# Turning projected tokens by transposing DMAs in place of TensorE, in a transformer kernel on one NeuronCore

## Chip, core and metric

The kernel runs on one NeuronCore of a Trainium2 chip. The metric is the device time of one execution in microseconds (us). The core has a matrix engine (TensorE, PE; its weight loads are listed as PEld), three engines for elementwise work (VectorE or DVE, ScalarE or ACT, GpSimd or POOL), a fifth that mostly issues DMAs (SyncE or SP), and 16 DMA engines. Engines run their own instruction streams and meet at semaphores.

## What is computed

Four sublayers over x of shape (4, 256, 256), each behind a layernorm and added to x: an fp8-quantised product with the context, a ternary-weight gated FFN, 8-bit cross attention with 16 heads, and grouped attention followed by a mixture of 16 experts, top 4. Only the attention of the last one is touched:

```python
h = _rms(x, ln_w)                                   # 4 batches of 256 tokens, D = 256
q = (h @ wq).reshape(B, S, NHEADS, HEAD_DIM)        # 32 heads of 64
k = (h @ wk).reshape(B, S, KVHEADS, HEAD_DIM)       # 8 heads of 64
v = (h @ wv).reshape(B, S, KVHEADS, HEAD_DIM)
q, k = _rope(q, k)
scores = jnp.einsum('bqhd,bkhd->bhqk', q, k) / np.float32(np.sqrt(HEAD_DIM))   # k repeated 4 times
scores = jnp.where(causal[None, None], scores, jnp.float32(-1e+30))
attn = jax.nn.softmax(scores, -1)
o = jnp.einsum('bhqk,bkhd->bqhd', attn, v).reshape(B, S, NHEADS * HEAD_DIM)
x = x + o @ wo
```

## The kernel before

Everything is written as one program for each engine, with semaphores by hand. Grouped attention lies between the cross attention and the experts, from about 342 to 641 us of the profiled span.

**Units.** It is done in `UNITS` = 64 units, 16 for each of the 4 batches: one of 8 groups of 4 query heads (with their shared key head) and one tile of 128 query tokens. An even unit has the first tile (128 keys), an odd one the second (256 keys). All engines walk the same loop `for i in range(UNITS + 3)` as a software pipeline. In step i TensorE does, in this order: `a_turn(i - 2)` (transposes of the probabilities, L1940, fp32), `a_score(i)` (L1923 to L1925: high part, causal mask, low part), a projection if one is due (`project`, six matmuls of 128x512 in `products`, L1756), a turn of tokens if one is due, `a_values(i - 2)` (L1957), `out_projection(i - 3)` (L1973). In an even step a turn comes ahead of the projection, in an odd step behind it. VectorE reads out the probabilities (L1459), takes reciprocals of the row sums (L1463), the low part of the output (L1467), the row maxima (L1452) and ropes projected tokens (L1431 to L1434). ScalarE does the four exponentials of a unit (L1021), the second half of the probabilities (L1006) and the high parts of outputs (L1012). GpSimd adds the two halves of a rope (L789), normalises the probabilities (`normalise`, L795), and takes the low part of roped tokens (`token_lo`, L783); beside these it cuts three experts' weights into high and low parts, one of three steps (L730 and L732, or L747) every fourth unit, nine in all.

**Projected tokens.** Each projection (`SIDE`, 12 for a batch) makes 128 tokens x 512 columns: queries of 8 heads, keys, or values. `SIDE` carries the unit in which it is due: the last four query tiles of a batch in its own units 0, 1, 2 and 4, and those of the next batch in units 5 and 6 (keys), 8 and 9 (values), 10, 12, 13 and 14 (first four query tiles). After roping, ScalarE writes the high fp16 part (`token_hi`, L990 and L996) and GpSimd the low part beside it, so that a query tile is 128 tokens x 8 heads x (64 high, 64 low); `q2` has room for four such tiles. Keys are held in two forms, `ka` (high, high) and `kb2` (low, zero).

**Turns.** The scores need tokens along the free dimension, so each of these tiles is turned: 8 blocks of 128 x 128 in fp16. There are 48 turns (`TURNS`): for each batch two for each of two key tiles and one for each of eight query tiles. The first six come before unit 0, on two banks of PSUM. The other 42 are done in a unit of their own, all on bank 4: `turn_tokens(r)` makes eight TensorE transposes (L1901) once the low part is there, the previous turn on the bank is read out and the second half of the probabilities, which shares the bank, is read; then `turned_tokens(r)` copies the bank (128x1024 fp16) into `qt`, `kat` or `kbt`: ScalarE for turns of odd units (L1000), VectorE for those of even units (L1446). Turns lie in units 2, 3, 5, 7 (own batch), 8 to 11 (next batch's keys), 13, 14, 15 and 17 (next batch's first queries). A score waits for the read-outs of its queries and keys.

**SyncE.** During attention its queue holds only the loads of the last two of the in-place experts (three DMAs of 256 KB each, `load_expert`, L565), each behind a wait for GpSimd's cuts, and then, behind the last projection, the fetching of stored experts (`expert_home`, L630).

Of the kernel before, what the change touches and what calls it, by code (L numbers as in the profile page):

```python
# [94 lines left out]
def turns_in_order():  # L95

    order = [(0, 0, -1, 4, "act"), (0, 1, -1, 3, "vec"), (1, 0, -1, 4, "act"), (1, 1, -1, 3, "vec"),
             (2, 0, -1, 4, "act"), (3, 0, -1, 3, "vec")]
    at = {(3, 0): 2, (3, 1): 3, (4, 0): 5, (4, 1): 7, (1, 0): 13, (1, 1): 14, (2, 0): 15, (2, 1): 17}
    keys = {(0, 0): 8, (0, 1): 9, (1, 0): 10, (1, 1): 11}  # L100
    later = []
    for n, (b, c, t, _) in enumerate(SIDE):
        if n < 4 or c == VAL:
            continue
        if c == KEY:
            later += [(n, h, (b - 1) * AU + keys[t, h]) for h in range(2)]
        else:
            later.append((n, 0, t if n < 8 else (b - 1 if c < 3 else b) * AU + at[c, t]))
    later.sort(key=lambda r: r[2])
    return order + [(n, h, u, 4, "act" if u % 2 else "vec") for n, h, u in later]  # L110


TURNS = turns_in_order()


def build(nc, a, out):
    top = ExitStack()
    with top:
# [307 lines left out]
        v_ready = sem("v_ready")  # L426
        tok_transposed = sem("tok_transposed")
        qt_act = sem("qt_act")
        qt_vec = sem("qt_vec")
        a_scores = sem("a_scores")  # L430
        a_max = sem("a_max")
# [76 lines left out]
        def turn_target(r):  # L508
            n, half = TURNS[r][:2]
            b, c, t, _ = SIDE[n]  # L510
            rows = slice(t * P, (t + 1) * P)
            if c == KEY:
                return (kbt if half else kat)[b % 2][:, :, rows]
            return qt[:, c * 8 - 8:c * 8, rows]

        def turns_at(u):
            return [r for r, x in enumerate(TURNS) if x[2] == u]

# [69 lines left out]
        def _(sp):  # L588
# [42 lines left out]

            for i in range(2):
                sp.wait_ge(e_kept[i], 16 * len(range(i, STORED, 2)))
            for n in range(STORED + 1, NE):
                sp.wait_ge(e_cut_ready, n)
                load_expert(sp, a, n)
            sp.wait_ge(proj, 12 * B)
            for e in range(4):
                expert_home(e)
# [210 lines left out]
        def _(act):  # L850
# [126 lines left out]
            def token_hi(n):  # L977
                b, c, t, _ = SIDE[n]
                if c == VAL:
                    act.wait_ge(proj, n + 1)  # L980
                    nc.scalar.activation(av[b % 2][:, t, :], ps[:, SIDE_BANK[n], :], ACT.Copy, scale=1.0 / WS)\
                        .then_inc(v_ready, 1)
                    return
                m = ROPES.index(n)
                y = yb[:, m % 2, :].rearrange("p (h d) -> p h d", d=HD)
                if c == KEY:
                    if b:
                        act.wait_ge(tok_transposed, turn_of(SIDE.index([g for g in SIDE if g[:3] == (b - 1, c, t)][0]), 1) + 1)
                    act.wait_ge(roped, m + 1)
                    nc.scalar.activation(ka[t][:, :, :, :], y.unsqueeze(2).broadcast_to([P, NG, 2, HD]), ACT.Copy)\  # L990
                        .then_inc(tok_hi, 1)
                else:
                    if QS.index(n) >= QRING:
                        act.wait_ge(tok_transposed, turn_of(QS[QS.index(n) - QRING]) + 1)
                    act.wait_ge(roped, m + 1)
                    nc.scalar.activation(half_heads(n)[:, :, 0, :], y, ACT.Copy).then_inc(tok_hi, 1)  # L996

# [33 lines left out]
            for i in range(UNITS + 3):  # L1031
                if i >= 3:
                    output_hi(i - 3)
                if 2 <= i < UNITS + 2 and i % 2:
                    pt_second(i - 2)
                for n in sides_at(i - 1) if i else []:
                    token_hi(n)
                for r in turns_at(i - 1) if i else []:
                    if TURNS[r][4] == "act":
                        turned_tokens(r)  # L1040
                if i < UNITS:
                    exponentials(i)

# [43 lines left out]
        def _(vec):  # L1087
# [398 lines left out]
            for i in range(UNITS + 3):  # L1486
                if 2 <= i < UNITS + 2:
                    pt_first(i - 2)
                if 1 <= i <= UNITS:
                    row_reciprocal(i - 1)  # L1490
                if i >= 3:
                    output_lo(i - 3)
                if i < UNITS:
                    score_max(i)
                if i > AU and i % AU == 3:
                    add_attention(i // AU - 1)
                for r in turns_at(i):
                    if TURNS[r][4] == "vec":
                        turned_tokens(r)
                for n in sides_at(i):  # L1500
                    if n in ROPES:
                        rope(n)
                if i == UNITS:
                    nc.vector.tensor_tensor(x[:, 0:T - TB, :], x[:, 0:T - TB, :], xn[:, 0:T - TB, :], ALU.add)
# [143 lines left out]
        def _(pe):  # L1648
# [241 lines left out]
            def turn_tokens(r):  # L1890
                n, half, _, bank, _ = TURNS[r]
                b, c, t, _ = SIDE[n]
                pe.wait_ge(tok_split, ropes_to(n))
                past = [q for q in range(r) if TURNS[q][3] == bank]
                if past:
                    pe.wait_ge(*read_out(past[-1]))
                if TURNS[r][2] > 2:
                    pe.wait_ge(a_pt2, (TURNS[r][2] - 1) // 2)
                for h in range(8):
                    src = (kb2 if half else ka)[t][:, h, :, :] if c == KEY else half_heads(n)[:, h, :, :]  # L1900
                    last = nc.tensor.transpose(ps_h[:, bank, h * P:(h + 1) * P], src.rearrange("p m d -> p (m d)"),  # L1901
                                               ident_h[:, :])
                last.then_inc(tok_transposed, 1)
# [4 lines left out]
            def a_score(u):  # L1908
                b, g, t = u // AU, u % AU // TB, u % TB
                L = (t + 1) * P  # L1910
                if u < 2:
                    pe.wait_ge(v_ready, 2)
                if u >= 2:
                    pe.wait_ge(a_exp, GH * (u - 1))
                if g == 0:
                    for half in range(2):
                        pe.wait_ge(*read_out(turn_of(place(b, KEY, t), half)))
                if g % 2 == 0:
                    pe.wait_ge(*read_out(turn_of(place(b, 1 + g // 2, t))))
                for h in range(GH):  # L1920
                    q = qt[:, g * GH + h, t * P:(t + 1) * P]
                    dst = head_scores(u, h)
                    mm(dst, q, kat[b % 2][:, g, 0:L], start=True, stop=False)  # L1923
                    mm(dst[:, t * P:L], ident_bf[:, :], causal[:, :], start=False, stop=False)  # L1924
                    last = mm(dst, q, kbt[b % 2][:, g, 0:L], start=False, stop=True)  # L1925
                last.then_inc(a_scores, 1)

            def a_turn(u):
                t = u % TB
                pe.wait_ge(a_norm, u + 1)  # L1930
                if u:
                    pe.wait_ge(a_pt, u)
                if t:
                    if u > 1:
                        pe.wait_ge(a_pt2, u // 2)
                    past = [r for r in range(len(TURNS)) if TURNS[r][3] == 4 and TURNS[r][2] < u + 2]
                    pe.wait_ge(*read_out(past[-1]))
                for k in range(t + 1):
                    for h in range(GH):
                        last = nc.tensor.transpose(ps[:, 3 + k, h * P:(h + 1) * P], ap_[u % 3][:, h, k * P:(k + 1) * P],  # L1940
                                                   ident[:, :])
                last.then_inc(a_pt_trans, 1)
# [38 lines left out]
            for i in range(UNITS + 3):  # L1981
                if 2 <= i < UNITS + 2:
                    a_turn(i - 2)
                if i < UNITS:
                    a_score(i)
                if i % 2 == 0:
                    for r in turns_at(i):
                        turn_tokens(r)
                for n in sides_at(i):
                    project(n)  # L1990
                if i % 2:
                    for r in turns_at(i):
                        turn_tokens(r)
                if 2 <= i < UNITS + 2:
                    a_values(i - 2)
                if i >= 3:
                    out_projection(i - 3)
# [162 lines left out]
```

## Time and profile before

| | |
|---|---|
| median of 3 runs | 829.93 us (827.43 to 830.5) |
| the profiled execution | 836.31 us, span 834.5 us |
| TensorE busy | 627.2 us (75% of the span) |
| VectorE, ScalarE, GpSimd busy | 566.4, 458.6, 463.4 us |
| grouped attention | about 342 to 641 us of the span |
| DMA, whole span | 67.00 MB, mean 80 GB/s |

The profile lists one execution. A page gives shares of busy time, the chain of work that ended last, and the costliest groups of instructions; other views give the same for a stretch, a line of the code or an engine. Busy spans of matmuls overlap in the pipeline, so that the chain, which counts only what a step adds, is shorter than the spans. "issue" is time in which an engine waited for nothing that the profile shows. The granted clock is a share of TensorE's full 2.4 GHz.

### The profile page before, as it was taken

What the parts mean: (1) busy time and instruction counts of PE and PEld (TensorE: products, weight loads), DVE (VectorE), ACT (ScalarE), POOL (GpSimd) and SP (SyncE); (2) the same over time, 40 slices, a digit from 0 to 9 for tenths busy, and PEclk for the clock granted to TensorE, in tenths of its full rate; (3) what the DMA queues carried; (4) which work ended last, traced back from release to release, by engine and by line L of the source; (5) the groups of instructions that cost most, each with busy time, mean ns of one, the idle gap of its engine ahead of it and who ended that gap; (6) DMA issues with size and microseconds to landing.
All of it is one profiled execution on the core that took longest, in us unless ns stands there. A gap on an engine that the chain in (4) does not pass through costs nothing.

```text
span 834.5 us, 16768 instructions
## 1 busy us (share of the span) xinstructions
PE 627.2 (75%) x5869; PEld 452.5 (54%) x5869; DVE 566.4 (68%) x1434; ACT 458.6 (55%) x1241; POOL 463.4 (56%) x424
## 2 busy tenths in 40 slices
PE   0326997278878647599899999999987349999960
PEld 0113666256656434477677777777776226666640
DVE  5999558777898788665667576666655674555535
ACT  4823432167877612566667676776765207776640
POOL 1041752178798812475778587756633326777740
PEclk9757988579999978899999999999999759999995
DMA  9400121225734600000100100000300823333427
GB/s 292 175 1 1 59 94 38 89 74 156 219 121 149 231 0 1 1 1 2 39 1 2 39 1 2 2 1 2 153 1 1 339 81 93 104 108 109 107 75 249
DMA packets 39115, 67.00 MB, mean 80 GB/s; under 512 B 5056, under 2 KB 31424, under 8 KB 38528
## 3 DMA queue, kind: packets, MB, share of 16 engines
q1 hardware_dynamic: 34528, 53.31, 19.1%
q0 software_dynamic: 4512, 12.71, 5.2%
q8 instruction: 44, 0.72, 0.4%
q14 instruction: 31, 0.25, 0.1%
HBM read 47.46 MB, written 18.55 MB: 79 GB/s over the span
## 4 chain that ended last, share of the span: by engine, by line
PE 57%; DVE 22%; issue 7%; ACT 6%; POOL 4%; DMA 3%; SPq 1%; POOLq 0%; DVEq 0%; ACTq 0%
PE ps L1756 10%; PE ps L2053 7%; PE ps L1957 5%; PE ps L1973 5%; PE ps L1940 5%; PE ps L2076 3%; PE ps L1901 2%; PE ps L1701 2%; PE ps L1723 2%; PE ps L1813 2%; ACT arena L937 2%; PE ps L1683 2%; PE ps L1925 2%; PE ps L1923 2%; DVE tiny L1452 1%
## 5 line engine op out<-in xcount | busy, mean ns | idle before, releaser
L795 POOL TENSOR_TENSOR arena<-arena,tiny 128x512 f32<-128x512 f32 x64 | 94.0, 1468 | 78.7 <-DVE tiny L1463 78.7
L1021 ACT ACTIVATE arena<-ps,tiny 128x128 f32<-128x128 f32 (+1 forms) x256 | 104.2, 420 | 40.7 <-DVE tiny L1452 40.5
L1459 DVE COPY arena<-ps 128x512 f32<-128x512 f32 x64 | 44.2, 691 | 85.4 <-PE ps L1940 85.4
L2053 PE MATMUL ps<-arena 128*128 (+1 forms) x282 | 70.0, 385 | 1.8 <-issue 0.7
L1756 PE MATMUL ps<-arena,xt_hi 128*128 128x512 f16 (+1 forms) x224 | 63.5, 369 | 3.6 <-DVE xt_lo L1241 3.0
L830 POOL DMA_INDIRECT arena<-h_store,arena x47 | 46.2, 982 | 33.2 <-DVE arena L1585 19.2
L1957 PE MATMUL ps<-arena 128*64 128x128 f32 x768 | 57.0, 284 | 8.3 <-DVE arena L1467 8.3
L1452 DVE TENSOR_REDUCE tiny<-ps 128x4 f32<-128x512 f32 x64 | 60.9, 952 | 1.2 <-PE ps L1925 0.9
L1599 DVE SCALAR_TENSOR_TENSOR ps<-ps,arena 128x256 f32<-128x256 f32 x47 | 20.3, 433 | 57.3 <-ACT arena L1076 57.3
L836 POOL DMA_INDIRECT y_store<-arena x47 | 46.5, 990 | 22.0 <-issue 11.3
L1923 PE MATMUL ps<-arena 128*128 128x128 f16 (+1 forms) x256 | 58.4, 247 | 0.2 <-ACT arena L1000 0.2
L1925 PE MATMUL ps<-arena 128*128 128x128 f16 (+1 forms) x256 | 58.5, 247 | 0.0
L937 ACT ACTIVATE arena<-arena 128x256 f32<-128x256 f32 x128 | 54.6, 505 | 2.9 <-DVE arena L1358 2.7
L789 POOL TENSOR_TENSOR arena<-arena 128x512 f32<-128x512 f32 x34 | 43.2, 1270 | 23.0 <-DVE arena L1434 22.9
L1957 PEld LDWEIGHTS ps<-arena 128*64 128x64 f32 x768 | 41.5, 138 | 24.9 <-issue 13.3
L1973 PE MATMUL ps<-arena 128*128 128x256 f16 x384 | 53.3, 275 | 2.0 <-DVE xn L1474 1.8
L1940 PE MATMUL ps<-ident,arena 128*128 128x128 f32 x384 | 53.3, 275 | 0.5 <-POOL arena L795 0.4
L783 POOL TENSOR_TENSOR arena<-arena 128x512 f16<-128x512 f32 x36 | 41.7, 1159 | 21.2 <-ACT arena L990 11.8
L1021 ACT ACTIVATION_READ_ACCUMULATOR arena<-ps,tiny 128x1 f32 x256 | 52.1, 204 | 0.0
L1924 PE MATMUL ps<-causal,ident_bf 128*128 128x128 bf16 x256 | 51.6, 220 | 0.0
L1683 PE MATMUL ps<-ident,work 128*128 128x128 f32 x64 | 14.6, 423 | 43.0 <-DVE work L1136 26.0
L1358 DVE CUSTOM_DVE_ANT_0 arena<-ps,arena 128x256 f32<-128x256 f32 x128 | 46.6, 420 | 0.1
(293 smaller groups left out, 1815.7 us busy)
## 6 DMA issues: line engine op xcount, KB each, us to landing
e_store<-arena SPq DMA_DIRECT2D x13, 768.0 KB, 4.3
arena<-e_store SPq DMA_DIRECT2D x13, 768.0 KB, 8.4
work<-w_dram SPq DMA_DIRECT2D x27, 256.0 KB, 4.6
xn<-w_dram SPq DMA_DIRECT2D x21, 256.0 KB, 4.6
arena<-w_gate_up_t_dram SPq DMA_DIRECT2D x2, 1024.0 KB, 8.8
arena<-wq_dram SPq DMA_DIRECT2D x2, 1024.0 KB, 7.7
arena<-wo_dram SPq DMA_DIRECT2D x2, 1024.0 KB, 5.5
work<-y_store SPq DMA_DIRECT2D x8, 256.0 KB, 5.2
```

What stands on the lines that cost most here:

```text
L795: nc.gpsimd.tensor_tensor(p, p, arec[:, u % 4, :].unsqueeze(2).broadcast_to([P, GH, L]), ALU.mult)\
L937: nc.scalar.activation(xp[:, i % 2, h, :], masked[:, i % 2, h, :], ACT.Exp, bias=xnm[:, i % 4, h:h + 1], scale=-1.0).then_inc(x_exp, 1)
L1021: nc.scalar.activation(ap_[u % 3][:, h, 0:L], head_scores(u, h), ACT.Exp, bias=anm[:, u % 4, h:h + 1], accum_out=asum[:, u % 4, h:h + 1]). ...
L1452: nc.vector.tensor_reduce(anm[:, u % 4, :].rearrange("p (m h) -> p m h", m=u % TB + 1), scores, AX.X, ALU.max, negate=True).then_inc(a_max, 1)
L1756: last = mm(dst, l, r, start=(n == 0), stop=(n == 3 * len(pairs) - 1))
L1923: mm(dst, q, kat[b % 2][:, g, 0:L], start=True, stop=False)
L1924: mm(dst[:, t * P:L], ident_bf[:, :], causal[:, :], start=False, stop=False)
L1925: last = mm(dst, q, kbt[b % 2][:, g, 0:L], start=False, stop=True)
L1940: last = nc.tensor.transpose(ps[:, 3 + k, h * P:(h + 1) * P], ap_[u % 3][:, h, k * P:(k + 1) * P], ident[:, :])
L1957: last = mm(ps[half * HD:(half + 1) * HD, 5, pair * P:(pair + 1) * P], av[b % 2][:, k, g * HD:(g + 1) * HD], apt[:, u % 2, k, h * P:(h + 1 ...
L1973: last = mm(ps[:, 6, t * D:(t + 1) * D], l, r[:, g * 2 + o, :], start=first, stop=final)
L2053: last = mm(ps[:, 2 + i % 2, :], xg[:, i % 2, x_half * KB + k, :], weights(hidden_weights(slot, w_half, k), i), start=(n == 0), stop=(n == 5))
```

## The change

The six turns before unit 0 stay. The 42 later ones are no longer done by TensorE and a read-out: SyncE issues for each a transposing DMA from the token tile in SBUF to `qt`, `kat` or `kbt` in SBUF. It waits for the low part of the tokens, for the turn four before it (a ring of four semaphores) and for the scores of the batch before that still read the target. Scores, and ScalarE's writing of high parts over older tiles, wait for the DMAs' semaphores. The two late loads of experts stand between the turns in SyncE's queue, each ahead of the first turn whose old unit lies above 14 and 26.

```diff
-    return order + [(n, h, u, 4, "act" if u % 2 else "vec") for n, h, u in later]
+    return order + [(n, h, u, None, "dma") for n, h, u in later]
+FIRST_TURNS = sum(r[2] < 0 for r in TURNS)
+TURN_RING = 4
+        qt_moved = [sem(f"qt_moved{i}") for i in range(TURN_RING)]
+        def moved(r):
+            return qt_moved[r % TURN_RING], 16 * len(range(FIRST_TURNS + (r - FIRST_TURNS) % TURN_RING, r + 1, TURN_RING))
+        def qt_there(r):
+            return read_out(r) if r < FIRST_TURNS else moved(r)
+        def source_free(r):
+            return (tok_transposed, r + 1) if r < FIRST_TURNS else moved(r)
@@ SyncE
-            for n in range(STORED + 1, NE):
-                sp.wait_ge(e_cut_ready, n)
-                load_expert(sp, a, n)
+            def turn_by_dma(r):
+                n, half, _, _, _ = TURNS[r]
+                b, c, t, _ = SIDE[n]
+                sp.wait_ge(tok_split, ropes_to(n))
+                if r >= FIRST_TURNS + TURN_RING:
+                    sp.wait_ge(*moved(r - TURN_RING))
+                if c == KEY:
+                    if b >= 2:
+                        sp.wait_ge(a_scores, (b - 1) * AU)
+                    src = (kb2 if half else ka)[t]
+                else:
+                    if b:
+                        sp.wait_ge(a_scores, (b - 1) * AU + (2 * c - 1) * TB + t + 1)
+                    src = half_heads(n)
+                sp.dma_start_transpose(turn_target(r), src.rearrange("p h m d -> p (h m d)"))\
+                    .then_inc(qt_moved[r % TURN_RING], 16)
+            more = STORED + 1
+            for r in range(FIRST_TURNS, len(TURNS)):
+                if more < NE and TURNS[r][2] > 12 * (more - STORED) + 2:
+                    sp.wait_ge(e_cut_ready, more)
+                    load_expert(sp, a, more)
+                    more += 1
+                turn_by_dma(r)
@@ ScalarE
-                        act.wait_ge(tok_transposed, turn_of(SIDE.index([g for g in SIDE if g[:3] == (b - 1, c, t)][0]), 1) + 1)
+                        act.wait_ge(*source_free(turn_of(SIDE.index([g for g in SIDE if g[:3] == (b - 1, c, t)][0]))))
+                        act.wait_ge(*source_free(turn_of(SIDE.index([g for g in SIDE if g[:3] == (b - 1, c, t)][0]), 1)))
-                        act.wait_ge(tok_transposed, turn_of(QS[QS.index(n) - QRING]) + 1)
+                        act.wait_ge(*source_free(turn_of(QS[QS.index(n) - QRING])))
-                for r in turns_at(i - 1) if i else []:
-                    if TURNS[r][4] == "act":
-                        turned_tokens(r)
@@ VectorE
-                for r in turns_at(i):
-                    if TURNS[r][4] == "vec":
-                        turned_tokens(r)
@@ TensorE
-                        pe.wait_ge(*read_out(turn_of(place(b, KEY, t), half)))
+                        pe.wait_ge(*qt_there(turn_of(place(b, KEY, t), half)))
-                    pe.wait_ge(*read_out(turn_of(place(b, 1 + g // 2, t))))
+                    pe.wait_ge(*qt_there(turn_of(place(b, 1 + g // 2, t))))
-                    past = [r for r in range(len(TURNS)) if TURNS[r][3] == 4 and TURNS[r][2] < u + 2]
+                    past = [r for r in range(FIRST_TURNS) if TURNS[r][3] == 4]
-                if i % 2 == 0:
-                    for r in turns_at(i):
-                        turn_tokens(r)
-                if i % 2:
-                    for r in turns_at(i):
-                        turn_tokens(r)
```

## Rows read from the trace of the kernel before

**Rows 1.** The page: busy us (share) xinstructions by engine; chain by engine

```profile
PE 627.2 (75%) x5869; PEld 452.5 (54%) x5869; DVE 566.4 (68%) x1434; ACT 458.6 (55%) x1241; POOL 463.4 (56%) x424
...
PE 57%; DVE 22%; issue 7%; ACT 6%; POOL 4%; DMA 3%; SPq 1%; POOLq 0%; DVEq 0%; ACTq 0%
```

**Rows 2.** Timeline of TensorE, 4 of 10 late turns: start, us, what, [idle before <-releaser]

```profile
354.34 0.61 PE L1901 MATMUL ps<-ident_h,arena 128*128 128x128 f16 x8 [2.74 <-ACT arena L1000]
...
412.51 0.61 PE L1901 MATMUL ps<-ident_h,arena 128*128 128x128 f16 x8 [2.24 <-issue]
...
536.69 0.61 PE L1901 MATMUL ps<-ident_h,arena 128*128 128x128 f16 x8 [1.02 <-issue]
...
584.79 0.61 PE L1901 MATMUL ps<-ident_h,arena 128*128 128x128 f16 x8 [1.14 <-issue]
```

**Rows 3.** Timeline of all engines around one such turn, 458.7 to 464

```profile
459.48 1.04 ACT L1000 ACTIVATE arena<-ps 128x1024 f16<-128x1024 f16 x1
...
459.67 1.89 POOL L795 TENSOR_TENSOR arena<-arena,tiny 128x1024 f32<-128x1024 f32 x1 [1.32 <-DVE tiny L1463]
...
460.62 0.61 PE L1901 MATMUL ps<-ident_h,arena 128*128 128x128 f16 x8 [1.18 <-issue]
...
461.52 3.10 POOL L747 TENSOR_TENSOR arena<-work,arena 128x1536 f16<-128x1536 f32 x1
...
463.71 0.49 PE L1940 MATMUL ps<-ident,arena 128*128 128x128 f32 x3
```

**Rows 4.** Windows, two batches: length, busy us (instructions) by engine, clock, DMA share, GB/s

```profile
385.00:461.00 76.00, 70.65 (x728) 54.52 (x726) 49.22 (x101) 50.48 (x166) 53.44 (x44) 0.98 0.04 12
461.00:537.00 76.00, 71.74 (x747) 55.07 (x744) 49.81 (x102) 51.90 (x173) 56.73 (x45) 1.00 0.04 12
```

**Rows 5.** Chain in order of time, 440 to 475: start, us, what

```profile
456.11 0.45 PE ps L1901 x8
...
459.45 1.18 issue
```

**Rows 6.** Waits of TensorE, 342 to 592: us in total, times, longest

```profile
PE ps L1901 <- issue: 11.4, 9, 2.2
PE ps L1901 <- ACT arena L1000: 2.7, 1, 2.7
PE ps L1973 <- DVE xn L1474: 1.2, 2, 0.6
```

**Rows 7.** Chain in order of time, last units, one round of two units

```profile
607.99 1.56 ACT arena L1021 x7
...
611.85 1.09 PE ps L1940 x8
...
615.69 1.56 ACT arena L1021 x7
```

**Rows 8.** Windows behind the two long holes (clock third from last)

```profile
354.30:357.30 3.00, 2.96 (x18) 1.49 (x20) 0.99 (x2) 1.29 (x8) 1.23 (x2) 0.68 0.00 0
...
414.00:417.00 3.00, 3.00 (x16) 1.44 (x15) 1.35 (x3) 0.38 (x1) 0.26 (x1) 0.53 0.02 5
```

**Rows 9.** The read-outs by line, first six turns included: ns min/median/max, first to last

```profile
L1000 ACT ACTIVATE arena<-ps x31: 1004/1043/1057, 335.7 to 609.7; 128x1024 f16<-128x1024 f16 x31
...
L1446 DVE COPY arena<-ps x17: 679/691/693, 338.5 to 585.4; 128x1024 f16<-128x1024 f16 x17
```

**Rows 10.** DMA inside attention, 342 to 592: queue, packets, MB, share; issues

```profile
q1 hardware_dynamic: 1632, 1.57, 2.0%
...
work<-w_dram SPq DMA_DIRECT2D x6, 256.0 KB, 3.2
```

**Rows 11.** Chain in order of time, where attention and the experts' first matmul stand

```profile
640.88 3.15 DVE x L1504
...
687.25 2.57 PE ps L2053 x6
```

**Rows 12.** The page: the hardware queue over the whole span

```profile
q1 hardware_dynamic: 34528, 53.31, 19.1%
```

**Rows 13.** Timeline of GpSimd: the first split query tiles of the 42

```profile
342.87 2.27 POOL L783 TENSOR_TENSOR arena<-arena 128x512 f16<-128x512 f32 x2 [6.80 <-ACT arena L996]
```

More of the change, by code:

```diff
@@ L1896, in turn_tokens @@
                     pe.wait_ge(*read_out(past[-1]))
-                if TURNS[r][2] > 2:
-                    pe.wait_ge(a_pt2, (TURNS[r][2] - 1) // 2)
                 for h in range(8):
```

## Prediction

> **What bounds the kernel now.** I read the shares of the page first: TensorE is busy for 75% of the span, and 57% of the chain that ended last runs over its matmuls, so it is the engine to ask about first [rows 1]. The change touches only grouped attention, which lies from about 342 to 641 us. There the windows by batch decide. The same turn of two following batches starts at 460.62 and 536.69, so a batch takes 76 us [rows 2, 3]. In such a stretch TensorE is busy 70.7 and 71.7 us at a granted clock of 0.98 and 1.00 (its upper level, 2.4 GHz), while VectorE has 49 to 50, ScalarE 50 to 52 and GpSimd 53 to 57 us [rows 4]. The chain in order of time says the same: matmul groups in the order of the program with nothing between them, and one hole of 1.18 us, which ends at a turn [rows 5]. The sum of TensorE's waits names that hole: of all its waits, those before the turning matmuls (L1901) are 11.4 + 2.7 us, and nothing else is above 1.2 us [rows 6]. So TensorE's time and the wait ahead of the turns set the pace, up to the last units, where nothing is projected any more and the chain runs in a ring over several engines [rows 7].
>
> **What goes from TensorE.** A turn is eight transposes. In the chain they move the end by 0.45 us, not the 0.61 that the pipelined span shows [rows 5]. 42 turns x 0.45 = **18.9 us**. All lie on the path: 12 of them come in each batch of 16 units, so 5.4 us of 76.
>
> **The stalls at the turns.** Ten turns begin late, by 2.74, 2.24 and eight times 1.02 to 1.23 us, together 14.1 us (2.7 + 11.4 of the sum of waits) [rows 2, 6]. The timeline at one of them shows why: all turns use bank 4; ScalarE begins reading the bank's last turn at 459.48 and needs 1.04 us, since it had the four exponentials of the unit ahead; the next turn starts at 460.62 [rows 3]. Such a turn stands in an even unit ahead of the projection, which waits for nothing late. Without turn and bank the projection starts at once. I take the whole **14.1 us** as gone and count below what is late next. After the two long holes the granted clock is 0.68 and 0.53 for 3 us (a mixture of the upper and the lower level) [rows 8]; 3 x 0.32 + 3 x 0.47 = 2.4 us were lost to it. The first hole won't close wholly, as normalising there was late too, so I take 1.5 of 2.4.
>
> **What goes elsewhere.** ScalarE loses read-outs of 1.04 us and VectorE of 0.69 us, some 20 each [rows 9]. Neither is on the chain in the dense part, so nothing is counted, but it is what makes room for the faster pace. SyncE's two late loads of experts come behind the turns in its queue: the one that was asked for in unit 12 now comes in 14 at the latest, lands in 3.2 us [rows 10] and is wanted by GpSimd in unit 16; the other is asked for in unit 24 as before, and the turns behind it, which now wait for it too, are wanted in 33. Nothing for either. The four stored experts that SyncE fetches behind the last turn come a unit or two later and are wanted at 687, over 70 us after the last turn was read (609.7) [rows 9, 11]: nothing.
>
> **What is late next.** The chain of VectorE's reciprocal, GpSimd normalising (459.67 for 1.89 us, so to 461.56), TensorE's transposes of the probabilities (463.71) has 2.15 us of slack [rows 3]. Turn and hole take 1.63 of it away: 0.5 us remain. GpSimd has more to do in that queue: with 53 to 57 us of work in a batch that would now take 76 - 5.4 - 3.5 = 67 us it is 80 to 85% full, and a cut of an expert's weights sits in its queue for up to 3.10 us [rows 3, 4]. Nine such cuts, and the four beginnings of a batch where six of seven units rope, are where new waits will come. I take 0.5 us for each of the nine and 1 us for each beginning, **8 us**; at best 2 (only the first beginning), at worst 18 (every turn's 0.45 us is waited for again).
>
> **What a transposing DMA costs.** No row shows one, so it is bounded. It moves 128 x 1024 halfwords, 256 KB. From below: the hardware queue moved 53.31 MB in 19.1% of the span, 334 GB/s while busy, so 0.8 us [rows 12]. By packets: that queue's took 0.191 x 16 x 834.5 / 34528 = 74 ns each, the loads inside attention 0.020 x 16 x 250 / 1632 = 49 ns [rows 10, 12]. If a packet carries 128 halfwords (one token's of one head) there are 1024, 64 for each engine: 3.1 to 4.7 us. If it carries 16 halfwords, 32 bytes, there are 8192, 512 for each engine: 25 us. I take 3.1 to 4.7, since the nearest row, 256 KB alone on the queue inside attention, lands in 3.2 us [rows 10].
>
> Whether this is hidden is a matter of two bounds. Latency: the turn with the least room is that of the second tile's first queries, projected in unit 12, split by GpSimd in 13 and read in 17, so 3 units of 76/16 = 4.75 us, 14 us; four may be in flight. Throughput: 12 turns a batch, so SyncE's queue must do one in 76/12 = 6.3 us to keep today's pace, 67/12 = 5.6 us for the new one. At 3.1 to 4.7 both hold, and the waits for the target (scores of the batch before) and the source ring (four query tiles back) were satisfied 5 units earlier. Nothing on ScalarE or TensorE then waits for a DMA: cost 0. If the cover is gone, the whole queue sets the time (rival A).
>
> **Sum.** 18.9 + 14.1 + 1.5 - 8 = 26.5 us. The profiled execution took 836.3 us (span 834.5), so it would take 809.8; the median of the runs is 829.93, which gives **803.4 us**. With the ends of the late waits and the clock: 796 to 815.
>
> **Rival A, the transposes are the bound.** If one takes more than 6.3 us and the queue does them one after the other, TensorE waits for queries and keys in every batch. At 74 ns a packet and 64 halfwords in each, it is 9.4 us: 42 of them from 345 us, when the first query tile is split [rows 13], end at 740, and 30 us follow from the last read-out to the end of attention (610.7 to 641, [rows 9, 11]), so 770 in place of 641: +129, **959 us**. At 8 us each it is 901. For it: pieces of the destination are short by nature (a column of the source), and the price by bytes tells nothing of them. Against: it takes packets smaller than the runs of 128 halfwords that a block of the source and a row of the target both offer. It ends on the slower side from 6.3 us on. Waiting of over 2 us would bring lower clock too, as after the two holes [rows 8].
>
> The Trainium skill (VectorE: DVE Perf Modes, section The three transpose paths) puts a DMA transpose of 128x128 bf16 at 1309 ns against 390 ns on TensorE. By it eight blocks, if they add up, are 10.5 us, which is this rival; if most of the 1309 ns is a fixed part, they don't. The trace's TensorE takes 0.45 us for all eight, pipelined [rows 5]. Another of its pages speaks the other way (Advanced Engine Details and Errata, section X-Bar Transpose): such DMAs as fast as plain ones, 350 to 400 GB/s, which would be 0.7 us for 256 KB and leave nothing of this rival. No row here shows a transpose, so neither enters the sum.
>
> **Rival B, another ring takes over early.** The last units show a ring of ScalarE's exponentials, VectorE and TensorE that takes 7.7 us for two units [rows 7]. With ropes and splits in VectorE's and GpSimd's queues it may come near today's 9.5 us for two (76/8). Then about two thirds of the 34.5 us that go come back as waits for GpSimd or VectorE: gain 12, **818 us**. For it: only 0.5 us of slack at the place above. Against: VectorE and ScalarE lose read-outs just there, and 67 us a batch still stands above the ring's 62 (8 x 7.7).
>
> **Rival C, nothing to be seen.** Transposes at just about 6 us: the turns come just in time, holes move from the bank to the landing: 828 us.
>
> **Chances.** Of the way from 0.8 to 25 us, taken by factors, ln(25/6.3) / ln(25/0.8) = 0.40 lies above the deciding 6.3; the nearest rows (3.1 to 4.7) lie below, so A gets 0.26. C, a narrow band, gets 0.05. Of the rest the forecast takes 0.56 and B 0.13, as B needs most of the freed time to be waited for again. A measurement of this kernel tells about 0.5% (4 us) from no change. Forecast and B are faster by more than that: 0.69; C is 0.05; A 0.26. The range must take in the near part of A (up to 8 us each): 794 to 900; the forecast's own is 796 to 815.
>
> **What would show it.** Right: no L1901 in the units after the first, no hole before the projections of even units, batches of 67 to 69 us between the same matmuls, transposing issues landing in 3 to 6 us, waits before L1940 for GpSimd's L795 of some us in total. Wrong: issues that land in over 20 us or one every 6 us and more, TensorE waiting before the scores (L1923) for a DMA, ScalarE's splitting waiting for one, a lower granted clock in the batches. If batches remain at 73 us or more with TensorE waiting for GpSimd, B is right.

## The result

| | before | after |
|---|---|---|
| median | 829.51 us (10 runs, 827.43 to 833.17) | 797.22 us (9 runs, 795.95 to 802.01) |
| ratio | | 0.9614, 95% interval 0.9593 to 0.9634 |
| grouped attention | 312.9 us | 281.0 us |
| one batch of 16 units | 75.9 us | 67.5 us |

The change takes 32.3 us off the median; 26.5 were forecast. Attention here and below runs from the first causal-mask matmul to the first fp32 transpose of the layernorm behind it (342.48 to 655.33 before, 336.23 to 617.19 after): 31.9 us less, which is all of the gain. The two profiled executions are further apart, 836.3 and 797.3 us. The other 6 us stand ahead of attention, in code that is the same: the profiled execution of the kernel before was itself 6.8 us above the median of its runs, and the granted clock from 60 to 100 us was 0.81 in the one and 0.91 in the other (0.80 in the kernel with all 48 turns below, which has the change too). I don't count them as the change's.

### The profile page after: what moved, and what is told of

Read it like the earlier page. It is cut to its first block, busy times and chain, and to the rows that moved or that the text cites. A ratio compares the mean times of both kernels' runs of the same rounds, so it can differ in the third digit from the quotient of the medians.

```text
span 795.4 us, 16092 instructions
## 1 busy us (share of the span) xinstructions
PE 598.1 (75%) x5533; PEld 428.6 (54%) x5533; DVE 556.3 (70%) x1420; ACT 432.2 (54%) x1213; POOL 465.1 (58%) x424
## 4 chain that ended last, share of the span: by engine, by line
PE 51%; DVE 24%; POOL 8%; issue 6%; ACT 6%; DMA 3%; SPq 1%; POOLq 0%; DVEq 0%; ACTq 0%
PE ps L1787 10%; PE ps L2076 8%; PE ps L2002 5%; PE ps L1986 5%; PE ps L1969 5%; PE ps L2099 3%; PE ps L1844 2%; PE ps L1754 2%; ACT arena L973 2%; PE ps L1714 2%; DVE arena L1493 2%; POOL arena L831 2%; DVE tiny L1486 2%; ACT arena L1058 1%; PE ps L2051 1%
## 5 line engine op out<-in xcount | busy, mean ns | idle before, releaser
L831 POOL TENSOR_TENSOR arena<-arena,tiny 128x512 f32<-128x512 f32 x64 | 93.8, 1466 | 62.9 <-DVE tiny L1497 62.7
L1493 DVE COPY arena<-ps 128x512 f32<-128x512 f32 x64 | 44.2, 691 | 75.4 <-PE ps L1969 75.4
L1986 PEld LDWEIGHTS ps<-arena 128*64 128x64 f32 x768 | 41.4, 136 | 32.3 <-issue 23.2
L1952 PE MATMUL ps<-arena 128*128 128x128 f16 (+1 forms) x256 | 58.5, 247 | 0.2 <-ACT arena L1037 0.2
```

Of the source, the lines that this page charges most:

```text
L831: nc.gpsimd.tensor_tensor(p, p, arec[:, u % 4, :].unsqueeze(2).broadcast_to([P, GH, L]), ALU.mult)\
L1493: nc.vector.tensor_copy(apt[:, u % 2, 0, :], ps[:, 3, :]).then_inc(a_pt, 1)
L1986: last = mm(ps[half * HD:(half + 1) * HD, 5, pair * P:(pair + 1) * P], av[b % 2][:, k, g * HD:(g + 1) * HD], apt[:, u % 2, k, h * P:(h + 1 ...
```

## The profile after

The page of the changed kernel, its busy times, its chain by engine and its hardware queue, which answer to [rows 1] and [rows 12]:

```profile
PE 598.1 (75%) x5533; PEld 428.6 (54%) x5533; DVE 556.3 (70%) x1420; ACT 432.2 (54%) x1213; POOL 465.1 (58%) x424
...
q1 hardware_dynamic: 78880, 64.33, 28.2%
...
PE 51%; DVE 24%; POOL 8%; issue 6%; ACT 6%; DMA 3%; SPq 1%; POOLq 0%; DVEq 0%; ACTq 0%
```

336 matmuls are gone (42 x 8), and TensorE's share of the span is the same 75%: the span shrank with its work. The queue has 44352 packets and 11.0 MB more, so 1056 packets for each turn. That fits 1024 of 256 bytes, which make up the 262 KB, and 32 more.

Two batches by windows, as in [rows 4]:

```profile
419.00:486.30 67.30, 65.73 (x648) 49.39 (x649) 47.33 (x99) 44.38 (x165) 55.61 (x46) 1.00 0.34 60
486.30:554.00 67.70, 65.95 (x648) 49.31 (x648) 47.41 (x99) 44.43 (x165) 50.01 (x37) 1.00 0.28 48
```

A batch had 70.7 to 71.7 us of TensorE's work in 76; it now has 65.7 to 66.0 in 67.3 to 67.7. The engine is still the bound and fuller than before. ScalarE lost 6.1 and 7.5 us of work, VectorE 2. The forecast was a batch of 67 to 69.

TensorE's waits in the dense part, 336 to 565 us, which answer to [rows 6]:

```profile
PE ps L1986 <- DVE arena L1501: 3.4, 15, 1.0
PE ps L2002 <- DVE xn L1508: 2.4, 3, 0.8
PE ps L1969 <- POOL arena L831: 2.3, 4, 1.0
PE ps L1787 <- DVE arena L1468: 0.4, 1, 0.4
```

No wait names a DMA and none stands before the scores (L1952), beyond 0.2 us at the first one. The holes of [rows 2] are gone. What is late in their place is small: the low parts of outputs (L1501) in the steps without a projection, the sum that closes a batch (L1508), and GpSimd's normalising (L831) twice at the beginning. Here is that beginning, and the three ends of a batch, in TensorE's timeline:

```profile
343.51 0.66 PE L1969 MATMUL ps<-ident,arena 128*128 128x128 f32 x4 [0.87 <-POOL arena L831]
347.70 1.09 PE L1969 MATMUL ps<-ident,arena 128*128 128x128 f32 x8 [0.98 <-POOL arena L831]
...
419.00 0.82 PE L2002 MATMUL ps<-arena 128*128 128x256 f16 x6 [0.80 <-DVE xn L1508]
...
486.31 0.82 PE L2002 MATMUL ps<-arena 128*128 128x256 f16 x6 [0.80 <-DVE xn L1508]
...
554.06 0.81 PE L2002 MATMUL ps<-arena 128*128 128x256 f16 x6 [0.80 <-DVE xn L1508]
```

The last three are the same instruction of three batches, 67.3 and 67.8 us apart. They serve as the ruler for every experiment.

The new operation itself, by its line (nanoseconds that SyncE spends on issuing one, minimum, median, maximum), and its time from issue to landing:

```profile
L663 SPq DMA_TRANSPOSE arena<-arena x36: 1232/1232/1891, 337.9 to 562.6; - x36
...
DMA to landing us min/median/max: 3.0/3.1/5.2
```

A turn lands 3.1 us after its issue, at worst 5.2; the three units that are there for it are 12.7 us at the new pace (14 in the forecast). 256 KB from HBM landed in 3.2 us in [rows 10]; that row gave the right latency. Issuing one keeps SyncE for 1.23 us, against 0.34 for a plain DMA of stored experts (L625 of the kernel before).

## Experiments

In each, one part is moved; the exceptions are named. "Attention" is the span defined above. Attention and batches are read from one profiled execution of each kernel.

| kernel | median us | attention us | a batch us |
|---|---|---|---|
| before | 829.5 | 312.9 | 75.8, 76.0 |
| changed | 797.2 | 281.0 | 67.3, 67.8 |
| changed + TensorE's transposes | 809.8 | 293.0 | 71.5, 71.5 |
| before, all read-outs on VectorE | 812.7 | 293.9 | 71.5, 71.5 |
| changed, each DMA twice | 797.3 | 281.0 | 67.3, 67.8 |
| changed, each DMA four times | 812.2 | 292.5 | 73.4, 67.7 |
| changed, each DMA five times | 858.5 | 343.7 | 87.0, 86.6 |
| changed, ring of one | 797.2 | 280.4 | 67.3, 67.7 |
| all 48 turns by DMA | 794.6 | 280.5 | 67.3, 67.7 |

### TensorE's own time, put back

```diff
+            def idle_turn(u):
+                pe.wait_ge(*read_out([r for r in range(FIRST_TURNS) if TURNS[r][3] == 4][-1]))
+                if u > 2:
+                    pe.wait_ge(a_pt2, (u - 1) // 2)
+                for h in range(8):
+                    nc.tensor.transpose(ps_h[:, 4, h * P:(h + 1) * P], ident_h[:, :], ident_h[:, :])
```

It is called at the 42 old places.

> The changed kernel, with eight TensorE transposes of a constant put back at each of the 42 old places (into bank 4, nobody reads them out and the next turn waits for nothing). Nothing of the result changes. It separates TensorE's own time from the wait for the read-out. Theory 1 (my sum): TensorE's time is on the path everywhere, so 42 x 0.45 = 18.9 us come back, about 816 us, and the holes of 14 us stay away. Theory 2 (another ring sets the pace since the change): the transposes fall into gaps that are now waited away, under 10 us come back, 800 to 807. Theory 3 (the waits for the bank were all of the gain): 0 to 3 us.

Measured: 809.76 us (808.19 to 810.66), ratio to before 0.9754 (0.9721 to 0.9786); 12.5 us over the changed kernel, 12.1 in attention. The three ends of a batch, and TensorE's waits from 336 to 577 us:

```profile
423.56 0.81 PE L2002 MATMUL ps<-arena 128*128 128x256 f16 x6 [0.60 <-DVE xn L1508]
...
495.05 0.81 PE L2002 MATMUL ps<-arena 128*128 128x256 f16 x6 [0.60 <-DVE xn L1508]
```

```profile
PE ps L2002 <- DVE xn L1508: 1.8, 3, 0.6
PE ps L1969 <- POOL arena L831: 1.0, 2, 0.5
```

So neither theory with a pure answer holds. 18.9 us of transposes went in and 12.1 came out. Most of the difference is waits that shrank with them: 3.5 us in the dense part in place of 8.7. The last 1.6 us stand in no wait; some 0.8 of them is an estimate from the granted clock up to the first end of a batch, 0.98 in the changed kernel and 0.99 here. It is the shape of the prediction's sum, 18.9 less the waits that it uncovers. It also splits the gain: 12.1 us for TensorE's time net of new waits, and 312.9 - 293.0 = 19.8 us for the holes and what they brought along.

### Who reads the bank

```diff
-    return order + [(n, h, u, 4, "act" if u % 2 else "vec") for n, h, u in later]
+    return order + [(n, h, u, 4, "vec") for n, h, u in later]
```

> The kernel before, with all 42 later turns read out by VectorE in place of half by ScalarE. It asks whether the ten holes before turns (14.1 us) are ScalarE's read-out standing behind four exponentials. Theory 1 (they are): the eight holes of 1.0 to 1.2 us and most of the two long ones go, as VectorE reads a turn of an odd unit in 0.69 us before it comes to the next unit; VectorE's queue grows by 21 x 0.69 us, which costs 2 to 5 us; 817 to 822 us. Theory 2 (the bank is waited for whoever reads it): holes remain at over 8 us and the time is 825 to 835.

Measured: 812.74 us (810.96 to 816.98), ratio 0.9773 (0.974 to 0.9806). TensorE's waits in the dense part, from 342 to 584 us:

```profile
PE ps L1973 <- DVE xn L1474: 1.8, 3, 0.6
PE ps L1940 <- POOL arena L795: 1.6, 2, 1.1
PE ps L1901 <- POOL arena L783: 0.2, 1, 0.2
```

Of the 14.1 us before L1901 nothing is left: the 0.2 us behind a splitting by GpSimd (L783) stood in the kernel before as well. ScalarE had 28 of the 42 read-outs, VectorE 14 ([rows 9] less the first six turns), so 28 moved; the prediction's "some 20 each" and the expectation's "half" misread this. One word in the kernel before is worth 18.9 us of attention, more than its holes: it was ScalarE's read-out behind four exponentials, and VectorE had room for it. That is about 60% of the gain in attention (18.9 of 31.9 us), to be had without any DMA; in the medians it is 16.8 of 32.3, about half. It is also the second kernel with TensorE's transposes and without holes: its attention is within 0.9 us of that of the dummies, by another way.

### The same DMAs twice

```diff
+                for i in range(COPIES):
+                    sp.dma_start_transpose(spare_turn(r, i), src.rearrange("p h m d -> p (h m d)"))\
+                        .then_inc(qt_moved[r % TURN_RING], 16)
```

`COPIES` is 1, `spare_turn` names unused SBUF, and the waits for a turn count the copies too (both not shown).

> The changed kernel, with every transposing DMA issued twice (the second into unused SBUF, and it is waited for too), so 24 in a batch of 67.5 us, one every 2.8 us. The traces show 1.23 us for an issue on SyncE's queue, 1024 packets of 256 bytes for a turn, and some 1.7 us of all 16 engines for each (0.29 x 265 us / 42, less the other loads). Theory 1 (a DMA has room for one in 5.6 us and 14 us of latency): two of them need 3.4 us, nothing waits, 797 us +- 1.5. Theory 2 (traffic in SBUF slows the engines that compute): the added traffic costs what the first 42 cost, some us, 800 to 805.

Measured: 797.34 us (795.64 to 798.44). Attention and batches are those of the changed kernel to 0.1 us. The DMA view from 420 to 555 us, its queue and one of its issues, and 20 of the copies by their line:

```profile
q1 hardware_dynamic: 51452, 13.36, 55.9%
...
arena<-arena SPq DMA_TRANSPOSE x32, 3.3
```

```profile
L673 SPq DMA_TRANSPOSE arena<-arena x20: 1232/1333/1555, 347.3 to 553.3; - x20
```

Theory 1 holds: with the queue at 56% in place of 30% nothing more waits, and no engine that computes was slowed by 42 more of them (TensorE busy for 597.6 us against 598.1, VectorE 557.6 against 556.3, GpSimd 465.0 against 465.1). An issue right behind another keeps SyncE for 1.33 us in place of 1.23.

### Four times and five times

The same edit with `COPIES` of 3 and 4 and `TURN_RING` of 2. In the fivefold one SyncE also waits for the last turns before it fetches stored experts.

> The changed kernel, with every transposing DMA issued four times (three into unused SBUF; a ring of two turns, so eight in flight), 48 in a batch. Theory 1 (the 16 engines take 1.7 us for each, one after the other): a turn takes 6.8 us against the 5.6 that a batch of 67.5 us allows, so the batches become 82 us long and the queue is the bound: 42 x 6.8 = 286 us from 339 us, then 30 us, against 603 before: +52, 845 to 860. TensorE waits before the scores, and the granted clock falls there. Theory 2 (only SyncE's 1.23 us of issue bind): 4.9 us a turn, nothing waits, 797 to 800. Theory 3 (each turn is served in its latency, 3.1 us): 12.4 us a turn, 42 x 12.4 = 521 us, over 1080 us.

> The changed kernel, with every transposing DMA issued five times (four into unused SBUF, ring of two). The fourfold one ran at 48 DMAs in a batch of 73.4 us, 1.53 us each, and cost 15 us. Theory 1 (the queue is the bound from there on): 60 DMAs a batch need 92 us at 1.53 us each (86 at the 1.43 us of its packets' rate), so 42 turns x 7.2 to 7.6 us = 302 to 319 us from 338, then 30 us: attention ends at 670 to 687 in place of 603, the time is 864 to 881. Theory 2 (the fourfold's cost was contention in SBUF, which grows with the traffic): a quarter more traffic, about 20 us over the changed kernel, 817.

Measured: 812.23 us (809.01 to 814.82) and 858.5 us (857.15 to 859.85), ratios 0.979 and 1.0344. The queue from 443 to 617 us in the fivefold one, its largest wait of TensorE, and TensorE's timeline over one of its batches:

```profile
q1 hardware_dynamic: 125195, 31.68, 107.0%
```

```profile
PE ps L1965 <- DMA work<-arena: 31.0, 2, 15.6
```

```profile
443.14 0.81 PE L2015 MATMUL ps<-arena 128*128 128x256 f16 x6 [0.80 <-DVE xn L1521]
...
501.50 1.11 PE L1982 MATMUL ps<-ident,arena 128*128 128x128 f32 x4 [15.40 <-POOL arena L844]
...
530.11 0.81 PE L2015 MATMUL ps<-arena 128*128 128x256 f16 x6 [0.80 <-DVE xn L1521]
```

The fourfold kernel came between its theories (845 to 860, or 797 to 800). In the fivefold one 60 DMAs take 87.0 us, 1.45 each: the transposes are the bound, as theory 1 had it, a little cheaper than forecast (864 to 881). Scores wait for them, 34.3 us in all, 31.0 of it in two waits.

Which part of their way is full? Here is SyncE's timeline inside the same batch, a line for 72 of its copies, and the time to landing of all copies:

```profile
489.29 2.71 SPq L674 DMA_TRANSPOSE work<-ct_hi  x2
492.05 1.62 SPq L580 DMA_DIRECT2D work<-w_dram  x3
493.77 1.59 SPq L671 DMA_TRANSPOSE arena<-ct_lo  x1
```

```profile
L674 SPq DMA_TRANSPOSE work<-arena x72: 1232/1335/2534, 342.1 to 642.2; - x72
...
DMA to landing us min/median/max: 3.2/3.4/5.8
```

SyncE issues without a break: between 443.14 and 530.11 its gaps add up to 2.7 us of 87.0. An issue takes 1.34 us, as it did in the twofold kernel with the queue at 56%, and each DMA still lands in 3.4 us. Ten may be in flight; had the 16 engines been what holds them up, they would pile up to 10 x 1.45 = 14 us (an estimate). SyncE's waits in this kernel never name the ring, which they do in the kernel with a ring of one. So what is full first is the engine that issues. The queue's share of 107% doesn't decide it, as times of packets overlap. How fast the 16 engines could go is shown by no run, nor whether an issue that takes over 2 us, as a few do, waits for them.

The largest wait inside the batch names GpSimd's normalising. GpSimd's own waits of that kernel from 340 to 640, and of the fourfold one, and its timeline at the wait:

```profile
POOL arena L779 <- DMA work<-w_dram: 39.0, 2, 22.4
```

```profile
POOL arena L776 <- DMA work<-w_dram: 11.4, 2, 6.0
```

```profile
497.29 1.36 POOL L779 TENSOR_SCALAR arena<-work,ff_ln_w 128x512 f16<-128x512 f32 x2 [16.59 <-DMA work<-w_dram]
```

The two late loads of experts stand between the transposes in SyncE's stream, and GpSimd waits for them ahead of a normalising. The load itself isn't slow: it was issued at 492.05 and landed in 3.2 us. GpSimd had stood since 480.7; it is the issue that came late. In the fourfold kernel that seemed to be all: its first two batches were 5 to 6 us too long, the third, without a load, 67.7. It was tried.

### Four times, without the loads in the queue

Cuts of the in-place experts and their loads go behind attention, once with each transpose four times and once with each once. SyncE's part of the edit:

```diff
             for r in range(FIRST_TURNS, len(TURNS)):
-                if more < NE and TURNS[r][2] > 12 * (more - STORED) + 2:
-                    sp.wait_ge(e_cut_ready, more)
-                    load_expert(sp, a, more)
-                    more += 1
                 turn_by_dma(r)
+            for more in range(STORED + 1, NE):
+                sp.wait_ge(e_cut_ready, more)
+                load_expert(sp, a, more)
```

> The fourfold transposes, with the cuts of the in-place experts and their two late loads behind attention. In the fourfold run the first two batches took 5 to 6 us longer than those of the changed kernel and the third, in which nothing is loaded, 67.7 us, the same; GpSimd waited 5.4 and 6.0 us for the loads. Theory 1 (a load that stands behind queued transposes lands late, GpSimd waits for it in front of a normalising, and TensorE for that; scores never wait for turns at four DMAs each): every batch is 67.3 to 67.8 us between the same matmuls, TensorE waits for GpSimd only at the beginning. Theory 2 (the queue itself is full and the turns come late): batches remain at 70 to 73 us, with waits before the scores. The whole time is that of cuts at the end, 820 us, plus 0 or 12.

Measured: 829.99 us (one run). TensorE's timeline over one batch:

```profile
422.59 0.81 PE L2007 MATMUL ps<-arena 128*128 128x256 f16 x6 [0.80 <-DVE xn L1513]
...
475.16 0.22 PE L1957 MATMUL ps<-arena 128*128 128x128 f16 x1 [1.41 <-DMA work<-arena]
481.52 0.27 PE L1957 MATMUL ps<-arena 128*128 128x256 f16 x1 [2.01 <-DMA work<-arena]
...
495.28 0.81 PE L2007 MATMUL ps<-arena 128*128 128x256 f16 x6 [0.80 <-DVE xn L1513]
```

My theory 1 fell. The batch is 72.7 us long, the next one 68.4, and scores wait for turns, 7.5 us in five waits. SyncE's gaps add up to 2.5 us in the 72.7, so its issuing is full here too: 50 DMAs fell into that batch (1.45 us each) and 48 into the next (1.43 each). Theory 2 of the fourfold kernel had named SyncE, but at 1.23 us an issue, 4.9 a turn; at 1.4 it is 5.6 to 5.8, just what a batch of 67.5 us has for each of its 12 turns. With the loads between them the same lack showed first as GpSimd's wait. The whole time, 10 us over the one below, says it too.

> The changed kernel, with GpSimd's cuts of the three in-place experts, and their loads, behind attention in place of every fourth unit. The whole time grows by 15 to 25 us, since they are then alone before the experts; only attention is read. Theory 1 (my prediction's term: nine cuts in GpSimd's queue each make TensorE wait some 0.5 us): batches shorten by 1 to 2 us (67.5 to 66). Theory 2 (GpSimd has room for them; the new waits come from VectorE's output parts and from the beginning): batches remain within 0.3 us of 67.5, and TensorE's waits behind GpSimd at the start of attention (0.87 and 0.98 us) remain.

Measured: 819.99 us (one run). The beginning, and two ends of a batch:

```profile
348.46 1.09 PE L1964 MATMUL ps<-ident,arena 128*128 128x128 f32 x8 [0.98 <-POOL arena L830]
...
419.18 0.82 PE L1997 MATMUL ps<-arena 128*128 128x256 f16 x6 [0.80 <-DVE xn L1503]
...
486.49 0.82 PE L1997 MATMUL ps<-arena 128*128 128x256 f16 x6 [0.80 <-DVE xn L1503]
```

67.3 us, as with the cuts, and the waits for GpSimd at the beginning are still there, so theory 2 holds. The second of the two batches is 67.3 as well, 0.4 shorter, and the first stretch, up to the first end of a batch, is 81.6 us in place of 82.3 to 83.0 in the kernels with cuts and with each transpose once or twice. The nine cuts together cost 1 to 2 us.

### A ring of one

```diff
-TURN_RING = 4
+TURN_RING = 1
```

> The changed kernel with a ring of one: each transposing DMA waits until the one before has landed. It shows whether several must be in flight. Theory 1 (each has 5.6 us, it needs 3.1 and an issue of 1.2): 797 us +- 1.5. Theory 2 (turns come in bunches, as the two forms of a key tile do, and what is read first is late): scores wait, over 800.

Measured: 797.21 us (796.46 to 797.88). Theory 1: one transpose in flight is enough at one for each turn.

### All 48 turns, and a sum on GpSimd

The first six turns get `None, "dma"` as well, and `FIRST_TURNS` is 0. In the second kernel VectorE's sum of the first three batches (L1535) moves to GpSimd, behind its last normalising; the third has only that.

> The changed kernel, with the six turns before unit 0 done by transposing DMAs too, so all 48. There the chain is: VectorE ropes, TensorE turns twice (1.9 us), ScalarE reads out (1.0), scores. Theory 1 (a DMA's latency of 3.1 us, behind a full path of splits, costs what turn and read-out cost, and VectorE's two read-outs among the ropes go): -2 to +1 us, 795 to 798. Theory 2 (latencies add up, as the fourth to sixth DMA are issued 1.2 us apart and land later): +2 to +5 us, 799 to 802.

> All 48 turns by transposing DMAs, and VectorE's sum of x and the attention of the first three batches (one instruction of 3.15 us, on the chain behind the last exponentials both before and after the change) on GpSimd, which stands idle there for 8 us. Theory 1: the first scores come some 5 us earlier in relation to the layernorm ahead (seen in the one profile of all 48), the sum's 3.1 us go, so 8 us under the changed kernel: 788 to 790. Theory 2: the 5 us were a matter of the granted clock of that execution; only the sum counts: 793 to 795.

> The changed kernel (six first turns on TensorE), with only the sum moved to GpSimd. Theory 1: -3.1 us, 794 us. Theory 2: GpSimd takes the sum more slowly and VectorE's last statistics wait for it: 797 and more. With the run of all 48 and the sum it gives the price of the first six turns: 5 us less there if the latency of a DMA beats turn and read-out, 0 otherwise.

Measured, in this order: 794.64 us (789.56 to 796.14), ratio 0.9554 (0.9506 to 0.9603); 792.5 us (789.77 to 793.61), 0.9532 (0.9507 to 0.9558); 797.74 us (796.68 to 801.56), 0.9616 (0.9586 to 0.9646). The transposes behind the layernorm and the first score of the kernel with all 48, and its chain ahead of that score:

```profile
317.43 3.65 PE L1709 MATMUL ps<-ident,work 128*128 128x128 f32 x16 [9.66 <-DVE work L1153]
...
337.52 0.22 PE L1947 MATMUL ps<-arena 128*128 128x128 f16 x1 [4.35 <-DMA arena<-arena]
```

```profile
331.50 1.25 SPq L664
332.85 1.29 SPq L664
334.24 3.15 DMA arena<-arena
```

20.1 us lie between the two, against 336.17 - 310.94 = 25.2 in the changed kernel; 21.3 with the sum moved. Two issues and a landing are 5.7 us, more than a turn and a read-out take. The gain is in what the first score waits for: VectorE's read-outs stand behind all six ropes in its stream, while in the kernel with all 48 the score starts at 337.52 with VectorE still at the last rope (to 339.2). Theory 1 of the first in its direction, and more than it gave. The sum brought nothing: its kernel alone runs like the changed one. That is the time of theory 2, but not its reason, as VectorE's statistics don't wait for GpSimd's sum (605.67 to 609.10) in that kernel. In its chain, shown first, the last unit waits for TensorE anyway; behind it stands the same place of the changed kernel:

```profile
601.97 1.56 ACT arena L1060 x7
...
604.41 0.66 PE ps L1986 x8
...
605.83 1.04 PE ps L1969 x8
...
606.89 0.69 DVE arena L1495
```

```profile
600.54 1.56 ACT arena L1058 x7
...
602.74 3.15 DVE x L1535
605.89 0.60 DVE arena L1493
```

From the exponentials to VectorE's next read of the probabilities (L1495, L1493 in the changed kernel) it is 4.9 us, and 5.4 with the sum between (600.54 to 605.89): 3.15 us on the chain were worth 0.4. The kernel with both is the fastest seen, and its interval lies below the changed kernel's; the six turns carry that, 3 to 5 us. Neither of its theories was right: its time is near that of the second, but by the turns and not by the sum.

## Why the prediction was right

It was right in what sets the pace and in what goes. The 5.4 us by which attention gained more than the forecast are terms of the wrong size: 4.2 at the holes, 1.2 at TensorE's time less new waits. 797.2 us is close to the lower end of the forecast's own 796 to 815.

- **The bound.** That TensorE's time and the holes set the pace of the dense part held: a batch was forecast at 67 us (76 - 5.4 - 3.5), at 67 to 69 with waits, and measured at 67.3 to 67.8.
- **What goes from TensorE, 18.9 us.** Put back, it costs 12.1, as it hides waits. With the forecast's 8 us of waits the net would be 10.9.
- **The holes, 14.1 + 1.5 us.** Mis-sized: 19.8 us measured (18.9 with VectorE reading). The mechanism is shown, by giving the read-outs to VectorE. Most of the missing 4 us is clock. The stretch up to the first end of a batch, in the kernel before and with the dummies (the granted clock is the third figure from the end):

```profile
342.50:440.30 97.80, 88.73 (x878) 66.89 (x878) 60.92 (x123) 61.88 (x207) 69.08 (x57) 0.95 0.03 9
```

```profile
336.80:423.60 86.80, 84.81 (x880) 65.61 (x879) 57.14 (x117) 53.41 (x198) 68.96 (x57) 0.99 0.30 59
```

  It is 11.0 us shorter for four holes of 7.3 us together. The clock gives 97.8 x 0.05 - 86.8 x 0.01 = 4.0 us (an estimate), of which I took 1.5, from 3 us behind each of the two long holes. A batch is 4.3 to 4.5 us shorter for three holes of 3.4. Beside each hole the first turn after it takes 0.61 us in the chain and not 0.45, which I had seen and not counted.
- **What is late next, 8 us.** The terms as I gave them (nine of 0.5, four of 1) add up to 8.5. TensorE's waits in the dense part, without those at turns, grew from 3.5 to 8.7 us, by 5.2. The reason that I gave for most of them was wrong: GpSimd's cuts, 4.5 us, cost 1 to 2. Of the 5.2 us, 3.2 are VectorE's output parts and the sum closing a batch; 1.9 are GpSimd's normalising, nearly all at the first beginning.
- **What goes elsewhere.** The "some 20 each" of read-outs for ScalarE and VectorE should have been 28 and 14. Nothing was counted for it.
- **What a transposing DMA costs.** Latency 3.1 us, as the nearest row had it. In a row one takes 1.45 us, less than my 3.1 to 4.7: a packet carries 256 bytes, as I took it, but takes 1.07 x 16 x 174 / 125195 = 24 ns, not 49 to 74. The prices came from larger packets, 960 to 1540 bytes on average, between HBM and SBUF. And what fills first is a term that I didn't have, SyncE's 1.2 to 1.4 us for each issue. The verdict, hidden, stood on a bound with room to spare. The range's upper end of 900 was for 8 us a turn; five DMAs a turn, 7.2 us, gave 858.5.
- **Rival A** is real, through SyncE's issuing. It begins to cost between two DMAs a turn (2.8 us, nothing lost) and four (5.6 to 5.8 us, 12 to 15 us lost), and it eats the whole gain between four and five (7.2 us), where I had put 6.3. The Trainium skill's 1309 ns for 128x128 (VectorE: DVE Perf Modes, The three transpose paths) doesn't add up over eight blocks: the whole turn has landed in 3.1 us. The Trainium skill's 350 to 400 GB/s (Advanced Engine Details and Errata, X-Bar Transpose) isn't reached in any run here: 262 KB in 1.45 us are 181 GB/s, with SyncE issuing without a break, so that these runs don't show what the 16 engines could do.
- **Rivals B and C** are out: the batch didn't stay above 68 us, and no score waited for a DMA.

## What to carry to other kernels

Where TensorE waits for a PSUM bank, look at what its reader does ahead of the read-out: here one engine's name in the schedule was worth 60% of the gain in attention, and half of it in the medians. A transposing DMA is a good place for small fp16 turns when each has a few us of latency to spare; count the 1.2 to 1.4 us for which each keeps the engine that issues it, and whatever stands behind them in that engine's stream, which comes late when it is full. And a wait that is taken away uncovers others: of 18.9 us of work on the bound engine 12.1 became time.

## What wasn't expected of the hardware

- A transposing DMA of 128 x 1024 halfwords within SBUF keeps SyncE for 1.23 us alone and 1.34 right behind another, lands in 3.1 to 3.4, and can follow the one before after 1.45 (60 in 87.0 us).
- 84 in place of 42 of them beside 281 us of matmuls and elementwise work changed no engine's time by anything that can be seen.
- A load of 3 x 256 KB that landed 3.2 us after its issue kept GpSimd waiting for up to 22.4 us, since SyncE was full of transposes and issued it late.
